# A convolution and expert kernel: weight loads on the image's queue, zero rows written apart, halves of a layer-norm step moved to the head of the next

### Which function is being tuned?

```python
# x: (4, 128, 128, 128); the three conv kernels are (128 channels, 7, 7), circular depthwise convolutions
xn = ln_c(x)                                     # layer norm over the channels
gate_A = sigmoid(conv(gate_A_kernel, xn));  gate_B = sigmoid(conv(gate_B_kernel, xn))
b = conv(B_kernel, xn) * gate_B
a = ifft(A_kernel alone, broadcast) * gate_A     # not zero in 49 pixels of an image only
h = exp(log_h after 8 steps of the scan built on softplus(a), softplus(b))
x = x + h @ W_out + b_out
t = ln_t(x)
p, i = top_k(softmax(t @ router_w + router_b), 2)
y = x + sum over the two of p / sum(p) * (t @ expert_w[i] + expert_b[i])
```

### What was edited?

Three things are changed. The loads of kernels, weights, biases and corner pixels leave ScalarE's queue and go on SyncE's, in between the loads of `xb`: after the third come the four kernels, then the fourth, then the rest of the weights, then the fifth and sixth. The table in DRAM is written in two ways: of its 21 rows of column offsets, the 14 that hold no taps are written from a zeroed Toeplitz buffer by two DMAs, and the 7 others by 16 DMAs from the table in SBUF, where 8 DMAs wrote all 21 rows before. And in the layer-norm loops, `ln_high` of the step before comes first in ScalarE's step and `ln_low` of the step before comes right after VectorE's first block, where both stood after other work before, `ln_low` behind `odd_copy`.

```diff
@@ -260,6 +260,7 @@
         corner_root = sem("corner_root")
         prep = sem("prep")
         table_out = sem("table_out")
+        zeros_out = sem("zeros_out")
         x_in = [sem(f"x_in{i}") for i in range(XB)]
         toep_in = [sem(f"toep_in{i}") for i in range(TB)]
         ln_stats = sem("ln_stats")
@@ -409,13 +410,35 @@
                 first = EDGE + (k - 1) * LNB if k else 0
                 sp.dma_start(xload[:, k % XB, 0:slots(k)], xb[:, first:first + slots(k)]).then_inc(x_in[k % XB], 16)
 
-            for k in range(XB):
+            for k in range(3):
                 ln_load(k)
+            for k, src in enumerate((gate_B_kernel, B_kernel, gate_A_kernel, A_kernel)):
+                sp.dma_start(kraw[:, k], src).then_inc(kernels_in, 16)
+            ln_load(3)
+            sp.dma_start(we_raw, expert_w.rearrange("e d c -> d e c")).then_inc(weights_in, 16)
+            sp.dma_start(rw_raw, router_w).then_inc(weights_in, 16)
+            sp.dma_start(w_raw, W_out).then_inc(weights_in, 16)
+
+            sp.dma_start(eb_raw[0:96], bass.AP(tensor=expert_b.tensor, offset=0, ap=[[0, 3 * R], [C, E], [1, C]]))\
+              .then_inc(weights_in, 16)
+            sp.dma_start(brd, bass.AP(tensor=b_out.tensor, offset=0, ap=[[0, 128], [1, C]])).then_inc(weights_in, 16)
+            rb_src = bass.AP(tensor=router_b.tensor, offset=0, ap=[[0, 128], [0, R], [1, E]])
+            sp.dma_start(rb4[:, :, :], rb_src).then_inc(weights_in, 16)
+            sp.dma_start(cx, xcorner.rearrange("(t p) c -> p t c", t=2)).then_inc(corner_in, 16)
+            for k in range(4, XB):
+                ln_load(k)
 
             def table_store(c):
 
-                src = table[c::CH].rearrange("p s j n i -> p (s j) (n i)")
-                sp.dma_start(tbl[:, :, :, c].rearrange("n s j x -> n (s j) x"), src).then_inc(table_out, 16)
+                for s in range(NS):
+                    src = table[c::CH, s, J0:J0 + KS].rearrange("p j n i -> p j (n i)")
+                    sp.dma_start(tbl[:, s, J0:J0 + KS, c], src).then_inc(table_out, 16)
+
+            def zero_rows(j0, j1):
+
+                n = (j1 - j0) * CH * ROW
+                src = toep[0:CHUNKS * NS, TB - 1].rearrange("p w c x -> p (w c x)")[:, 0:n]
+                sp.dma_start(tbl[:, :, j0:j1].rearrange("n s j c x -> (n s) (j c x)"), src).then_inc(zeros_out, 16)
 
             def toep_load(n, g):
 
@@ -429,12 +452,16 @@
                     dst = toep[row + w0 * SH:row + w1 * SH, n % TB, g * GW:(g + 1) * GW]
                     sp.dma_start(dst.rearrange("p w c x -> p (w c x)")[:, 0:RUN], src).then_inc(toep_in[n % TB], 16)
 
+            sp.wait_ge(toep_zero, TB)
+            zero_rows(0, J0)
+            zero_rows(J0 + KS, JT)
             for k in range(XB, LN_STEPS):
                 ln_load(k)
             sp.wait_ge(table_ready, 2 * NS)
             for c in range(CH):
                 table_store(c)
-            sp.wait_ge(table_out, 16 * CH)
+            sp.wait_ge(zeros_out, 16 * 2)
+            sp.wait_ge(table_out, 16 * NS * CH)
             sp.wait_ge(toep_zero, TB)
             for n in range(CHUNKS * WG):
                 toep_load(*divmod(n, WG))
@@ -641,18 +668,6 @@
             a.add_instruction(mybir.InstLoadActFuncSet(
                 name=nc.get_next_instruction_name(), act_func_set_id=LN_EXP_SET, ins=[], outs=[],
                 engine=mybir.EngineType.Activation))
-            for k, src in enumerate((gate_B_kernel, B_kernel, gate_A_kernel, A_kernel)):
-                a.dma_start(kraw[:, k], src).then_inc(kernels_in, 16)
-            a.dma_start(we_raw, expert_w.rearrange("e d c -> d e c")).then_inc(weights_in, 16)
-            a.dma_start(rw_raw, router_w).then_inc(weights_in, 16)
-            a.dma_start(w_raw, W_out).then_inc(weights_in, 16)
-
-            a.dma_start(eb_raw[0:96], bass.AP(tensor=expert_b.tensor, offset=0, ap=[[0, 3 * R], [C, E], [1, C]]))\
-              .then_inc(weights_in, 16)
-            a.dma_start(brd, bass.AP(tensor=b_out.tensor, offset=0, ap=[[0, 128], [1, C]])).then_inc(weights_in, 16)
-            rb_src = bass.AP(tensor=router_b.tensor, offset=0, ap=[[0, 128], [0, R], [1, E]])
-            a.dma_start(rb4[:, :, :], rb_src).then_inc(weights_in, 16)
-            a.dma_start(cx, xcorner.rearrange("(t p) c -> p t c", t=2)).then_inc(corner_in, 16)
             a.wait_ge(consts, 1)
 
             def ln_log_var(k):
@@ -692,11 +707,11 @@
                 ln_log_var(k)
                 ln_root(k)
             for k in range(LN_STEPS):
-                ln_scale(k)
+                if k:
+                    ln_high(k - 1)
                 if k + 2 < LN_STEPS:
                     ln_log_var(k + 2)
-                if k:
-                    ln_high(k - 1)
+                ln_scale(k)
                 if k + 2 < LN_STEPS:
                     ln_root(k + 2)
                 if k >= 3:
@@ -993,6 +1008,8 @@
                 if more:
                     ln_sums(k + 3)
                 ln_apply(k, 0, 1)
+                if k:
+                    ln_low(k - 1)
                 if more:
                     ln_squares(k + 3)
                 if dve_blocks(k) > 1:
@@ -1003,10 +1020,8 @@
                     pieces[k]()
                 if k >= 3:
                     odd_copy(k - 3)
-                if k:
-                    ln_low(k - 1)
+            ln_low(LN_STEPS - 1)
             odd_copy(RB - 2)
-            ln_low(LN_STEPS - 1)
             odd_copy(RB - 1)
 
             def denominator(m):
```

### What does the profiler show before the change?

One profiled execution on the slowest core, in us unless ns is written; L12 is line 12 of the kernel. 1 busy time (PEld: TensorE's weight loads), 2 busy tenths in 40 slices (PEclk: granted clock), 3 DMA queues, 4 the chain that ended last, 5 costly groups with the idle time before them and its releaser, 6 DMA issues.

```text
span 337.1 us, 9068 instructions; the slowest of 8 cores (329.8 to 337.1 us)
## 1 busy us (share of the span) xinstructions
PE 236.8 (70%) x2205; PEld 155.1 (46%) x2205; DVE 267.0 (79%) x1028; ACT 236.5 (70%) x667; POOL 189.8 (56%) x338
## 2 busy tenths in 40 slices
PE   0005464756899999805888889888898987787780
PEld 0002121313799999804765555554555543333220
DVE  2598989653146999992487999999999999999872
ACT  1098789662147888871497898888989888866661
POOL 8600000003999889445013487767778777666784
PEclk9999998757699999955597999999999999999997
DMA  6943399563055565086000000000000000000010
GB/s 153 285 137 89 115 39 31 18 193 134 2 170 201 205 220 213 2 247 251 2 2 0 3 32 35 1 34 32 34 32 35 32 22 13 32 34 33 31 65 32
DMA packets 16674, 27.31 MB, mean 81 GB/s; under 512 B 8025, under 2 KB 9583, under 8 KB 16623
## 3 DMA queue, kind: packets, MB, share of 16 engines
q1 hardware_dynamic: 13744, 25.82, 32.2%
q10 hardware_dynamic: 2879, 0.92, 1.1%
HBM read 21.81 MB, written 4.93 MB: 79 GB/s over the span
## 4 chain that ended last, share of the span: by engine, by line
PE 36%; DVE 31%; issue 21%; ACTq 4%; ACT 3%; DVEq 2%; POOL 1%; POOLq 0%
PE PS L1225 16%; DVE work L1147 11%; PE PS L1251 4%; DVE XN L973 3%; DVE stats L930 3%; PE PS L1190 3%; PE PS L1191 3%; DVE mi L1113 2%; PE PS L1299 2%; PE PS L1301 2%; PE PS L1300 2%; PE PS L1233 1%; ACTq L647 1%; DVE stats L1066 1%; PE PS L1250 1%
## 5 line engine op out<-in xcount | busy, mean ns | idle before, releaser
L788 ACT ACTIVATE work<-PS,wsel 128x128 f32<-128x128 f32 x256 | 83.7, 369 | 16.9 <-PE PS L1301 15.5
L1147 DVE SCALAR_TENSOR_TENSOR work<-PS,wsel,work 128x128 f32<-128x128 f32 x256 | 83.2, 339 | 7.7 <-PE PS L1301 2.8
L1299 PE MATMUL PS<-weh,XN 128*128 128x512 f16 x128 | 48.3, 378 | 23.4 <-DVE work L1147 21.7
L1225 PE MATMUL PS<-toep,XN 128*128 128x48 f16 (+1 forms) x1152 | 55.4, 214 | 1.1 <-DVE XN L979 1.1
L1225 PEld LDWEIGHTS PS<-toep,XN 128*128 128x128 f16 x1152 | 55.3, 102 | 1.6 <-issue 1.6
L1301 PE MATMUL PS<-weh,XN 128*128 128x512 f16 x128 | 48.4, 378 | 0.0
L1300 PE MATMUL PS<-wel,XN 128*128 128x512 f16 x128 | 48.4, 378 | 0.0
L582 POOL TENSOR_TENSOR work<-work 128x512 f32<-128x512 f32 x32 | 40.6, 1268 | 3.6 <-ACT work L788 3.3
L1190 PE MATMUL PS<-XN,perm 128*128 128x512 f16 x40 | 23.0, 576 | 21.5 <-DVE XN L973 21.5
L486 POOL MEMSET cga<- 128x49 f32 x1 | 0.1, 140 | 67.0 <-ACT cxT L716 67.0
L1299 PEld LDWEIGHTS PS<-weh,XN 128*128 128x128 f16 x128 | 12.3, 96 | 44.2 <-issue 36.3
(11 more groups left out here) (155 smaller groups left out, 603.1 us busy)
## 6 DMA issues: line engine op xcount, KB each, us to landing
toep<-tap_table SPq DMA_DIRECT2D x64, 169.8 KB
hs<-xb SPq DMA_DIRECT2D x10, 512.0 KB, 5.5
XN<-xt SPq DMA_DIRECT2D x8, 512.0 KB, 9.0
y<-work SPq DMA_DIRECT2D x16, 256.0 KB, 2.0
tap_table<-work SPq DMA_DIRECT2D x8, 89.2 KB, 14.9
raw<-expert_w ACTq DMA_DIRECT2D x1, 512.0 KB
hs<-xb SPq DMA_DIRECT2D x1, 320.0 KB, 3.6
work<-xcorner ACTq DMA_DIRECT2D x1, 91.0 KB
```

What stands on the lines that cost most here:

```text
L788: ins = a.activation(ys[:, r, e * C:(e + 1) * C], PY[2 * (r % 2) + 1][:, e * C:(e + 1) * C], ACT.Copy, scale=wsel[:, n % TD, r, HALF + e:H ...
L1147: v.scalar_tensor_tensor(out=acc[:, n % OD, r], in0=PY[2 * (r % 2)][:, e * C:(e + 1) * C], scalar=wsel[:, n % TD, r, e:e + 1], in1=acc[:, ...
L1225: ins = p.matmul(into[:, :, :, lo:hi], XN[:, c, xl, s * WB:s * WB + NBLK], taps[:, :, :, u:u + hi - lo, wl], start=t == 0, stop=t == len(t ...
L1299: p.matmul(bank, hi, wh[s], start=True, stop=False)
```

### How fast was the old version?

| what | value |
| --- | --- |
| time, median of 3 runs | 339.79 us |
| the profiled execution's own time | 338.75 us |
| its span in the trace, slowest of 8 cores | 337.1 us |
| spans of the 8 cores | 329.8 to 337.1 us |
| TensorE busy in the span | 236.8 us (70%) |
| VectorE busy | 267.0 us (79%) |
| ScalarE busy | 236.5 us (70%) |
| table stores issued (8) | 40.2 to 49.9 us |
| table stores, issue to landing, median | 14.9 us |
| Toeplitz loads issued (64) | 65.2 to 131.2 us |
| `ln_stat`, 8 blocks in one step | about 1.65 us |
| one pass of `ln_scale`, 7 blocks | 2.9 us |
| `ln_high`, `ln_low`, one copy of `odd_copy` by ScalarE, by VectorE (means) | 1.05, 1.21, 0.59, 0.69 us |

### What did the forecast say?

The prediction took the layer norm to bound the kernel where the change acts, setting the convolution's start at 86.88 us; 3 + 1 + 6.5 = 10.5 us off that start gave 329.5 us, range 325 to 335 us.

### Faster or slower?

New time over old: 0.9728, so faster.

The kernel took 330.14 us (median of 4 runs, 329.71 to 331.22) where it took 339.37 us before on the same chip: a ratio of 0.9728, with a 95% interval of 0.9681 to 0.9775. The forecast was 329.5 us. The profiled execution took 330.32 us, with a span of 328.8 us on its slowest core, core 7; before, the slowest was core 6. The ratios in this document come from executions in the chip's normal, faster state alone, while the medians are over all of them, so a ratio is not always the quotient of two medians.

What follows compares the result with a forecast made beforehand.

Steps and rivals of the forecast that it cites:

- The start: First layer-norm steps: without ScalarE's load issues, the sums that start at 25.14 us should start about 3 us earlier.
- The full steps: Layer-norm steps with ScalarE busy 6.00 and VectorE 5.78 of 6 us: no work removed, 1 us counted.
- The tail: Last layer-norm steps, no sums left: a step falls from 5.85 to about 4.2 us; four steps save 6.5 us.
- The table: Table stores before the convolution: a third of the rows by 16 issues, ending sooner, not setting the start at about 76 us.
- What follows the convolution: The convolution and what follows it keep their durations.

### Why the time came out as forecast, and why two of its terms were wrong

The measured 330.14 us is near the forecast 329.5 us, and the forecast named the cause: VectorE's low half stood behind the copy of the turned blocks. But two terms of its sum were off in opposite ways and cancelled: that the total came so close is luck.

**The main cause.** At the end of the layer norm, before the change, each step was one closed loop: low half, turn on TensorE, copy, next low half. With the low half ahead of the copy, the next turn's input is made while TensorE turns the blocks before, and a step took 3.45 us for 5.83. This one place carries the gain: with only the low half put back behind the copy the kernel took 342.07 us (1.011 times the kernel before, on the same chip), against 330.14 us with it early (0.973 times), and the convolution started at 90.0 us for 77.1. With only ScalarE's high half put back the kernel took 332.63 us (0.984 times).

**The start: forecast 3 us earlier, measured 3.7 us later (wrong in sign).** The forecast saw ScalarE issue loads until 16.17 us and took that time as the term; it mentioned that the fifth and sixth image loads would stand behind the weights, and priced that too low. ScalarE did begin at 6.99 us. But VectorE then waited 7.48 us for the fifth image load, and its sums of that step began at 23.55 us where they began at 19.84 us. The load landed 10.5 us after its issue, no later than before (12.2 us); but SyncE issued it at 12.95 us, behind the weights, where it had issued it at 2.92 us. With the weights back on ScalarE's queue it was issued at 2.91 us again, these sums began at 20.2 us for 23.2 (means of the cores) and the convolution 3.0 us earlier; the kernel took 328.45 us (0.970 times the kernel before), which is not clear of the changed kernel's 0.973. The Trainium skill, DMA: Bandwidth & Descriptors, section "Queues, rings and completion order", says that each DMA engine takes descriptors of one ring in order and takes turns between the queues. The traces fit this: with the weights in a queue of their own, the fifth load was in 11.5 us after its issue, by 14.4 us; behind them, in one queue, it came at 23.5 us. The same page says under "Issuing engines are not separate DMA queues" that issuing from several engines only saves the sequencer's time. That time shows here, as 10 us of issues ahead of the fifth load; no run separates it from the wait behind the weights in the queue, and a kernel with all the image loads issued ahead of the weights on the one queue was not run.

**The full steps: forecast 1 us, measured 0.8 us.** From the sums of the second full step to those of the last, 28.7 us became 27.9. The forecast read two full engines from one stretch of 6 us. Over 28 to 46 us VectorE was the fuller one, busy for 16.4 of 18 us before and 16.7 after, while ScalarE went from 13.8 to 15.5 us.

**The tail: forecast 6.5 us, measured 12.3 us on the slowest cores, nearly twice that.** The forecast took a step of 4.2 us, still paced by a turn of 3.9 us, its length at half clock. Measured were 3.45 us for 5.83, which is 9.5 us over four steps, and another 2.8 us at the two ends (1.66 us from the last sums to the first of these low halves, 1.16 us from the last low half to the convolution). With the loop open, the two vector engines' own work set the step: over the four steps of the slowest core ScalarE was busy for 13.3 and VectorE for 13.1 of 13.8 us.

The granted clock rose too, but that is not what made the step short. On the slowest core it was 1.00 from 64 to 76 us where it had been 0.50 to 0.68. Yet on core 3 it stood at 0.50 through the second of these steps, with TensorE busy for all 3.44 us of it, and the step took as long as the slowest core's at 1.00 (3.45 us); the four steps took 13.76 to 13.78 us on all eight cores. Before the change the clock did count: the fourth step took 6.18 us at 0.50 on core 3 and 4.36 us at 1.00 on core 4, and four steps took 20.0 to 23.3 us. So the closed loop let the half clock through to the time, and the open one did not. No core stood at half clock through all four steps after the change, so whether the turn would set the step then is open.

What lifts the clock is not shown either. The Trainium skill, TensorE: Matmul & The Clock Gate, section "Part 1: The HAM clock gate", says that the throttled clock is the default and that activity releases it. These rows can't tell: with the high and the low half both put back to their old places, TensorE was busy for 14.5 of the 24 us from 34 to 58 us at 1.00, and for 7.6 of the 12 us from 70 to 82 us at 0.50. With the low half alone put back, the clock was at 0.53 and 0.50 from 70 to 82 us.

**The table: forecast not to set the start, and it did not.** The first load of the convolution's (Toeplitz) matrices went at 57.0 us. With the table's writes put back it went at 72.7 us and the kernel took 330.50 us, the same time; the convolution then waited 2.2 us on such loads in the slowest core. So the split is worth nothing measurable in the time here, but without it the slack is used up.

**What follows the convolution: forecast unchanged, measured 1.2 us longer.** GpSimd's weight preparation moved forward by less than the convolution did, and VectorE waited for it at the corner's gate. With that gate moved four chunks later, the stretch from the convolution's last matmul to the last softplus went from 11.5 back to 10.3 us; the kernel took 328.77 us, in ratio (0.972) the same as without it, so a gain in the time is not shown.

On the slowest cores the terms add up: −3.7 + 0.8 + 12.3 gives 9.4 us, by which the convolution started earlier (77.5 for 86.9 us). In the mean of the cores it was 8.3 us earlier, less the 1.2 us behind it, and the matmuls themselves ran 0.5 us less: 7.6 us at the last softplus. What remains to the 9.2 us by which the time fell is that of the slowest core alone, and wasn't taken apart: the mean span of the cores fell by 8.0 us.

### What carries over to other kernels?

In a pipeline over in-order engines, follow one step around: if an engine's piece for the next step stands behind its wait for the step before, the loop closes and every engine idles for part of it, and moving that one piece ahead of the wait is worth far more than its own length. Price the opened loop by each engine's own work in a step, and not by the turn through the closed one: here the turn of 3.9 us at half clock was taken for the limit, and ScalarE's and VectorE's 3.3 us of work a step set it. Look at several cores before giving a clock as a cause; here they had different clocks and the same step. Moving load issues off a busy engine moves their time to the engine that takes them over; look for what then stands behind them. Here it was the fifth image load, issued 10 us later.

### What did the runs show of the hardware?

The fifth image load, 512 KB, took 10.5 us from issue to landing behind some 0.9 MB of weights in the same queue; before, issued at 2.92 us right behind four other image loads, it took 12.2 us, where the median of such loads was 5.5 us. ScalarE was held for 15 us by eleven issues, most of it in three of them (4.3, 3.1 and 1.9 us before the change), while the same eleven on SyncE's queue took some 10 us (2.43 to 12.90, less the image load between). Writing the whole table in runs of 136 bytes took 25 us from first issue to the first load behind it (26.6 us where it was put back); with two thirds of it written as zero rows in long runs before that (two DMAs, 8.3 us in the median from issue to landing), the third that was left took 12 us, from 45 us on. With the high and the low half both put back to their old places, TensorE's granted clock stayed at 0.50 from 70 to 82 us while it was busy for 3.82 of every 6 us, with a pause of 2.18 us in front of each turn; from 34 to 58 us of the same run it was 1.00, with TensorE busy for 14.5 of 24 us. And the same step of the layer norm took 3.44 us on a core whose clock was 0.50 and 3.45 us on one at 1.00.
